# Attention score units in halves: a ring of four single PSUM banks in place of two double ones, with the order of the work searched anew

### Which function is being tuned?

```python
# L0 (self, then cross), masked; L1; L2 (one key head, window of 128); L3
energy = jnp.einsum('nqhd,nkhd->nhqk', q, k)
energy = jnp.where(mask == 0, jnp.float32(-1e+20), energy)
attn = jax.nn.softmax(energy / jnp.sqrt(jnp.float32(E)), axis=-1)
out = jnp.einsum('nhqk,nkhd->nqhd', attn, v).reshape(N, Sq, E)
...
x = _L0_xattn_ref(x, ctx_1024, ...)
x = _L1_xattn_ref(x, ctx_1024, ...)
x = _L2_xattn_ref(x, ctx_1024, ctx_1024, ...)
x = _L3_xattn_ref(x, ctx_1024, ctx_1024, ...)
```

### What does the change do?

The four unit banks are the same memory, now as four buffers of one bank each, each with its own semaphore. TensorE fills a bank with one tile of a unit (a query tile of the maxima, a key tile of the exponentials), signals, and goes on to the next bank of the ring. VectorE reduces each half with an instruction of its own, ScalarE takes the exponentials of each half with one of its own, and both count their halves. Each half waits only for the half that used its bank four halves earlier, and weighing waits for the exponentials of the tile that it reads. The order of the steps in the chains, of the setup steps, and the interleaving string ORDER are new as a whole; the steps are the same.

```diff
--- before.py
+++ after.py
@@ -70,8 +70,9 @@
     _n += AT[_name][1]
 VALUE_BIASES = ["bv_l1", "bv_l2", "bv_l3"]
 
-UNIT_BUFS = 2
+UNIT_BUFS = 4
 PROB_BUFS = 4
+OUTS = 2
 WORK = 2
 QUERY_STACKS = 2
 KEY_STACKS = 3
@@ -82,27 +83,27 @@
 MIXES = 4
 
 CHAIN = (
-    "self.loadxt self.ksplit self.q self.qsplit self.max0 self.max3 self.max2 self.max1 self.pieces0 self.max4 "
...
+    "self.loadxt self.ksplit self.q self.qsplit self.max0 self.max3 self.max1 self.max2 self.pieces0 self.max4 "
...
@@ -117,45 +118,45 @@
 
 
 SETUP_STEPS = (
-    "par0 par1 fold wo_self par4 wo_cross columns_l1 par5 par6 turn_wo par8 par7 row_l2 par3 columns_l3 par2 row_l1 "
-    "row_l3 turn_bo bg wg "
+    "par0 par1 fold par5 wo_self wo_cross columns_l1 turn_wo par6 par7 par4 row_l2 columns_l3 row_l1 row_l3 turn_bo "
...
-    "0AAAAss0As00AA1AAABsBABss00A000B21000B10001ss0B000B0B11B0s010B00sBA010001010sB0C0111010C110s111C01s0"
...
+    "0AssA1AsA000sssAA1AsA000B00BA000B00AB1021s0B000B02BB0A001s0s0011B1B0000110001110110s00A1111s1B010CA0"
...
@@ -319,8 +320,8 @@
         wo_turned = summed[2]
         band = wo_turned
 
-        unit_psum = [ps(f"unit{i}", [P, T, 2, S]) for i in range(UNIT_BUFS)]
-        out_psum = [ps(f"out{a}", [P, 2, S]) for a in range(2)]
+        unit_psum = [ps(f"unit{i}", [P, 2, S]) for i in range(UNIT_BUFS)]
+        out_psum = [ps(f"out{a}", [P, 2, S]) for a in range(OUTS)]
         work_psum = [ps(f"work{i}", [P, 2, S]) for i in range(WORK)]
 
 
@@ -391,18 +392,19 @@
         def scaled(b, l):
             return quarter(b, l, 0)
 
-        def wait_free_unit(pe, key):
-
-            n = UNIT_NO.place[key] % UNIT_BUFS
-            before = UNIT_NO.earlier(key, UNIT_BUFS)
-            if before and before[2][:3] == "max":
-                pe.wait_ge(maxed, MAX_NO.upto(before))
-            elif before:
-                pe.wait_ge(exped, EXP_NO.upto(before))
-            return unit_psum[n], unit_filled[n]
-
-        def wait_full_unit(eng, key):
-            n = UNIT_NO.place[key]
+        def wait_free_unit(pe, key, half):
+
+            n = T * UNIT_NO.place[key] + half
+            if n >= UNIT_BUFS:
+                before, part = UNIT_NO.keys[(n - UNIT_BUFS) // T], (n - UNIT_BUFS) % T
+                if before[2][:3] == "max":
+                    pe.wait_ge(maxed, T * MAX_NO.place[before] + part + 1)
+                else:
+                    pe.wait_ge(exped, T * EXP_NO.place[before] + part + 1)
+            return unit_psum[n % UNIT_BUFS], unit_filled[n % UNIT_BUFS]
+
+        def wait_full_unit(eng, key, half):
+            n = T * UNIT_NO.place[key] + half
             eng.wait_ge(unit_filled[n % UNIT_BUFS], n // UNIT_BUFS + 1)
             return unit_psum[n % UNIT_BUFS]
 
@@ -664,7 +666,7 @@
                         n = PIECES_NO.place[key]
                         a = int(step[-1])
                         half = HALF_NO.place[b, l, f"max{4 * a}"] % HALVES
-                        pool.wait_ge(maxed, max(MAX_NO.upto((b, l, f"max{4 * a + k}")) for k in range(4)))
+                        pool.wait_ge(maxed, T * max(MAX_NO.upto((b, l, f"max{4 * a + k}")) for k in range(4)))
                         if n >= HALVES:
 
                             wait_full_work(pool, tuple(PIECES_NO.earlier(key, HALVES)[:2])
@@ -731,13 +733,13 @@
                     s = b % SLOTS
                     if step[:3] == "exp":
                         n = EXP_NO.place[key]
-                        bank = wait_full_unit(act, key)
-
                         before = EXP_NO.earlier(key, PROB_BUFS)
                         if before:
                             act.wait_ge(weighed, WEIGH_NO.upto(before[:2] + (f"weigh{int(before[2][3:]) // 2}",)))
-                        a_.activation(probs[:, n % PROB_BUFS, :, :, 0:width(l)], bank[:, :, :, 0:width(l)], ACT.Exp,
-                                      scale=SCALE[l]).then_inc(exped, 1)
+                        for k in range(T):
+                            bank = wait_full_unit(act, key, k)
+                            a_.activation(probs[:, n % PROB_BUFS, k, :, 0:width(l)], bank[:, :, 0:width(l)], ACT.Exp,
+                                          scale=SCALE[l]).then_inc(exped, 1)
                     elif step in ("turn0", "turn1"):
                         n = TURN_NO.place[key]
                         bank, taken = wait_full_work(act, key)
@@ -747,10 +749,10 @@
                     elif step == "out0":
                         wait_hidden_free(act, key)
                         act.wait_ge(weighed, WEIGH_NO.upto((b, l, "weigh1")))
-                        a_.copy(out_t(b, l)[:, 0:2, :], out_psum[0][:]).then_inc(out_taken, 1)
+                        a_.copy(out_t(b, l)[:, 0:2, :], out_psum[OUT_NO.place[key] % OUTS][:]).then_inc(out_taken, 1)
                     elif step == "out1":
                         act.wait_ge(weighed, WEIGH_NO.upto((b, l, "weigh3")))
-                        a_.copy(out_t(b, l)[:, 2:4, :], out_psum[1][:]).then_inc(out_taken, 1)
+                        a_.copy(out_t(b, l)[:, 2:4, :], out_psum[OUT_NO.place[key] % OUTS][:]).then_inc(out_taken, 1)
                     elif step in ("ksplit", "qsplit"):
                         high(key)
                     elif step in ("lnT", "lnqT"):
@@ -792,7 +794,7 @@
                 v.memset(values[s][:], 1.0)
                 v.memset(values_l2[s][:], 1.0)
                 v.memset(key_l2[s][ROWS:P, :, :], 1.0)
-            for a in range(2):
+            for a in range(OUTS):
                 v.memset(out_psum[a][:], 0.0)
             v.memset(max_pieces[:], 0.0)
             v.memset(ones, 1.0)
@@ -950,9 +952,10 @@
 
                             last = HALF_NO.earlier(key, HALVES)
                             dve.wait_ge(max_cut, PIECES_NO.upto(last[:2] + (f"pieces{int(last[2][3:]) // 4}",)))
-                        bank = wait_full_unit(dve, key)
-                        v.tensor_reduce(neg_max[:, n % HALVES, :, 2 * (u % 4):2 * (u % 4) + 2], bank[:, :, :, 0:width(l)],
-                                        AX.X, ALU.max, negate=True).then_inc(maxed, 1)
+                        for t in range(T):
+                            bank = wait_full_unit(dve, key, t)
+                            v.tensor_reduce(neg_max[:, n % HALVES, t, 2 * (u % 4):2 * (u % 4) + 2], bank[:, :, 0:width(l)],
+                                            AX.X, ALU.max, negate=True).then_inc(maxed, 1)
                     elif step in ("ksplit", "qsplit"):
                         low(key)
                     elif step == "ctxln":
@@ -1098,20 +1101,20 @@
                     pe.wait_ge(queries_placed, 96 * QSPLIT_NO.upto((b, l, "qsplit")))
                     if l in ("self", "cross"):
                         pe.wait_ge(negs, NEG_NO.upto((b, "self", "inputs" if l == "self" else "negc")))
-                bank, filled = wait_free_unit(pe, key)
                 queries, keys = query_buffer(b, l), key_buffer(b, l)
                 masked = neg[l][b % SLOTS] if l in neg else None
                 n = width(l)
                 for t in range(T):
+                    bank, filled = wait_free_unit(pe, key, t)
                     if masked is not None:
-                        pe.matmul(bank[:, t, :, 0:n], ident_b[:], twice(masked[:, t, 0:n], n),
+                        pe.matmul(bank[:, :, 0:n], ident_b[:], twice(masked[:, t, 0:n], n),
                                   start=True, stop=False)
                     for i in range(2):
                         h = 2 * u + i
-                        last = pe.matmul(bank[:, t, i, 0:n], queries[0:ROWS, h, t * P:(t + 1) * P],
+                        last = pe.matmul(bank[:, i, 0:n], queries[0:ROWS, h, t * P:(t + 1) * P],
                                          keys[0:ROWS, 0 if l == "l2" else h, columns(l, t)],
                                          start=masked is None, stop=masked is None or i == 1)
-                last.then_inc(filled, 1)
+                    last.then_inc(filled, 1)
 
             def scores_for_exp(key):
 
@@ -1122,24 +1125,24 @@
                 if u % 4 == 0:
                     n = TURN_NO.place[b, l, f"turn{u // 4}"]
                     pe.wait_ge(max_placed[n % 2], 16 * (n // 2 + 1))
-                bank, filled = wait_free_unit(pe, key)
                 queries, keys = query_buffer(b, l), key_buffer(b, l)
                 masked = neg[l][b % SLOTS] if l in neg else None
                 n = width(l)
                 for k in range(T):
+                    bank, filled = wait_free_unit(pe, key, k)
                     if l == "l2":
-                        pe.matmul(bank[:, k, :, 0:n], ident_b[:], twice(masked[:, k, 0:n], n),
+                        pe.matmul(bank[:, :, 0:n], ident_b[:], twice(masked[:, k, 0:n], n),
                                   start=True, stop=False)
                     elif masked is not None:
                         for t in range(T):
```

(64 more changed lines are left out.)

### What does the profiler show before the change?

One profiled execution on the slowest core, in us unless ns is written; L12 is line 12 of the kernel. 1 busy time (PEld: TensorE's weight loads), 2 busy tenths in 40 slices (PEclk: granted clock), 3 DMA queues, 4 the chain that ended last, 5 costly groups with the idle time before them and its releaser, 6 DMA issues.

```text
span 2492.2 us, 49538 instructions
## 1 busy us (share of the span) xinstructions
PE 2363.5 (95%) x18862; PEld 1745.2 (70%) x18862; DVE 1568.9 (63%) x2673; ACT 1120.0 (45%) x1761; POOL 517.7 (21%) x1120
## 2 busy tenths in 40 slices
PE   6999999999998999999999999999999999999976
PEld 4777777777776676777767677777777677777654
DVE  6757576666757657466675676666665757576422
ACT  3344445544444535435353544444453544545422
POOL 4211113222212222121113122111222212121100
PEclk9999999999999999999999999999999999999987
DMA  7412122321211132212111331121222312211100
GB/s 214 149 39 61 41 64 63 92 64 51 70 49 48 50 83 67 71 53 70 44 53 53 92 85 50 40 74 53 66 71 60 79 48 62 57 49 40 39 18 22
DMA packets 164233, 159.13 MB, mean 64 GB/s; under 512 B 17824, under 2 KB 162720, under 8 KB 162976
## 3 DMA queue, kind: packets, MB, share of 16 engines
q1 hardware_dynamic: 164000, 155.97, 22.9%
HBM read 35.71 MB, written 4.19 MB: 16 GB/s over the span
## 4 chain that ended last, share of the span: by engine, by line
PE 71%; issue 12%; DVE 8%; ACT 3%; DVEq 2%; POOL 2%; POOLq 1%; SPq 1%; DMA 1%; ACTq 0%
PE work L1078 17%; PE work L1069 13%; PE unit L1139 8%; PE out L1161 7%; PE unit L1111 7%; PE unit L1107 5%; PE unit L1135 4%; DVE neg_max L954 4%; PE work L1060 3%; PE work L1276 2%; ACT probs L739 1%; PE unit L1131 1%; PE work L1306 1%; DVE hidden_t L974 1%; DVEq L873 1%
## 5 line engine op out<-in xcount | busy, mean ns | idle before, releaser
L954 DVE TENSOR_REDUCE neg_max<-unit 128x4 f32<-128x1024 f32 (+1 forms) x640 | 727.2, 1163 | 286.6 <-PE unit L1111 281.5
L739 ACT ACTIVATE probs<-unit 128x1024 f32<-128x1024 f32 (+1 forms) x640 | 606.8, 980 | 474.1 <-PE unit L1139 471.2
L1078 PE MATMUL work<-par,hidden_t 128*128 128x256 f32 x1792 | 416.8, 382 | 5.3 <-ACT hidden_t L694 2.2
L1111 PE MATMUL unit<-key_stack,query_stack 96*128 96x256 bf16 x2048 | 350.8, 276 | 23.1 <-issue 8.2
L1078 PEld LDWEIGHTS work<-par,hidden_t 128*128 128x128 f32 x1792 | 332.1, 190 | 55.3 <-ACT hidden_t L694 4.8
L1139 PE MATMUL unit<-query_stack,key_stack 99*128 99x256 bf16 x2048 | 345.7, 276 | 11.0 <-ACT probs L739 4.3
L1069 PE MATMUL work<-tok_t,par 128*128 128x256 f32 x1408 | 335.6, 386 | 3.0 <-ACT tok_t L694 1.9
L1111 PEld LDWEIGHTS unit<-key_stack,query_stack 96*128 96x128 bf16 x2048 | 191.9, 99 | 142.4 <-DVE neg_max L954 23.1
L1069 PEld LDWEIGHTS work<-tok_t,par 128*128 128x128 f32 x1408 | 260.8, 193 | 40.8 <-ACT tok_t L694 4.5
L1161 PE MATMUL out<-probs,values 128*17 128x256 f32 x4096 | 269.2, 386 | 1.2 <-ACT probs L739 1.1
L1139 PEld LDWEIGHTS unit<-query_stack,key_stack 99*128 99x128 bf16 x2048 | 192.5, 98 | 73.9 <-ACT probs L739 14.6
(11 more groups left out here) (163 smaller groups left out, 3293.7 us busy)
## 6 DMA issues: line engine op xcount, KB each, us to landing
query_stack<-query_pieces SPq DMA_DIRECT2D x480, 128.0 KB, 2.4
key_stack<-key_pieces SPq DMA_DIRECT2D x384, 128.0 KB, 2.4
tok_t<-in_x_features SPq DMA_DIRECT2D x16, 256.0 KB, 2.7
c_in<-in_ctx SPq DMA_DIRECT2D x16, 256.0 KB, 3.0
ctx_t<-in_ctx_features SPq DMA_DIRECT2D x16, 256.0 KB, 3.0
x_in<-in_x SPq DMA_DIRECT2D x16, 256.0 KB, 3.2
m_in<-in_mask_self SPq DMA_DIRECT2D x16, 256.0 KB, 3.1
m_in<-in_mask_cross SPq DMA_DIRECT2D x16, 256.0 KB, 3.1
```

Source lines behind the costliest of these rows:

```text
L739: a_.activation(probs[:, n % PROB_BUFS, :, :, 0:width(l)], bank[:, :, :, 0:width(l)], ACT.Exp, scale=SCALE[l]).then_inc(exped, 1)
L954: v.tensor_reduce(neg_max[:, n % HALVES, :, 2 * (u % 4):2 * (u % 4) + 2], bank[:, :, :, 0:width(l)], AX.X, ALU.max, negate=True).then_inc( ...
L1078: last = pe.matmul(bank[:, t, :], src[:, t * P:(t + 1) * P], weight, start=(n == 0), stop=(n == len(parts) - 1))
L1111: last = pe.matmul(bank[:, t, i, 0:n], queries[0:ROWS, h, t * P:(t + 1) * P], keys[0:ROWS, 0 if l == "l2" else h, columns(l, t)], start=ma ...
```

### What were the times without the change?

| what | value |
|---|---|
| time, median of 3 runs | 2492.68 us (2490.92 to 2495.97) |
| profiled execution: its own time, its span | 2494.33 us, 2492.2 us |
| granted TensorE clock, mean | 0.983 |
| TensorE busy (matmuls) | 2363.5 us, 95% |
| VectorE busy | 1568.9 us, 63% |
| ScalarE busy | 1120.0 us, 45% |
| GpSimd busy | 517.7 us, 21% |
| VectorE maxima (L954), 640 instructions | 727.2 us |
| ScalarE exponentials (L739), 640 instructions | 606.8 us |

### What happened to the run time?

The edit saved 1.5% of the run time.

| | before | after |
|---|---|---|
| time, median | 2492.39 us (2490.92 to 2495.97) | 2455.34 us (2454.12 to 2456.20) |
| ratio, 95% interval | | 0.9849 [0.9832, 0.9866] |
| span of the profiled execution | 2492.2 us | 2452.6 us |
| TensorE busy, rest of the span | 2363.5, 128.7 us | 2348.5, 104.1 us |
| waits of TensorE's matmuls for a reader to free a unit bank, all lines summed | 24.2 us in 64 | 7.1 us in 23 |

The account below looks back on a forecast made before the run. The prediction took TensorE to bound the kernel wherever the change acts. Its terms summed as 2492.7 - 12 (banks free earlier) + 3 (added instructions) = 2483.7 us, stated as 2483, range 2463 to 2504 us.

Parts of the forecast that it names:

- 12 us from banks that come free earlier: TensorE's waits for unit banks: banks return after half a reduction or exponential, so two thirds of 18.1 us go, 12 us.
- 3 us for the added instructions: All engines: 640 more reductions, added exponentials and 1280 more TensorE places with a wait or signal cost 3 us on the path.
- a few us either way: TensorE's other waits: the new order of steps moves them by a few us either way, entered as nothing in the sum.
- What bounds the kernel: TensorE in the two middle stretches: busy 968.99 and 971.47 of 1000 us each, leaving 59.5 us idle to win.
- the 18.1 us of the four largest waits: TensorE waiting for a unit bank to come free, 7.4 + 4.3 + 3.8 + 2.6 us over the whole run.
- The 50 ns of VectorE for each added instruction: VectorE's reductions: some 50 ns each does not shrink with size, so 640 more cost about 30 us, mainly off the path.
- The rival: TensorE's stream: waits between halves cost 10 ns for each of 1280, plus later layer norms, giving 2503 us; chance of slower 0.27.

### Why the prediction had the direction and missed the size

The prediction said 2483 us, 9.7 us faster: 12 us from banks that come free earlier, less 3 us for the added instructions, and a few us either way from the new order. The kernel took 2455.3 us, below the range of 2463 to 2504 us.

**The main cause is the finer ring, and it is larger than its booked waits.** In place of two buffers of two banks that are filled and given back whole, four buffers of one bank are handed over half a unit at a time. With the halves alone, in the old order, the kernel took 2470.3 us against 2494.5 (ratio 0.9903 [0.9888, 0.9918]), so they carry 24 of the 37 us. The new order on top of them carries the other 13 to 15 us. The new order alone, with whole units, took 2568.4 us: it is a gain only on the ring of halves. The 2470.3 us lie inside the range; it is the order's share that took the kernel below it.

**What bounds the kernel was read rightly.** TensorE was busy 97% of the middle of the run before the change and nearly 98% after it, and the gain came from its idle time and from its short stops.

**The step that failed first: the 12 us, taken from the 18.1 us of the four largest waits of TensorE's matmuls on unit banks.** Two thirds of these waits were to go, and about two thirds went: with the halves alone they came to 6.6 us. But the time fell by 24 us, so the waits of matmuls were the wrong measure. A score matmul of 256 columns is drawn 272 ns long while the next one starts 110 ns after it, so up to 0.16 us of a stop hides in what looks like busy time. The weight loads of the units, drawn 98 ns long, show more of such stops: they waited 84.2 us for the readers of units before the change, where the matmuls waited 24.2 us. With the halves alone the profiled span fell by 24.4 us, 15.1 us of it idle time and 9.3 us busy time, with not one matmul fewer. The whole change took 24.6 us of idle and 15.0 us of busy time. The full size shows only in the distances from the start of one matmul to the start of the next: those from a unit to the next unit or from other work into a unit came to 278.0 us before and to 239.1 us with the halves alone, 38.9 us less, and 16.9 us came back between the halves of units. The Trainium skill, Perfetto Trace Analysis, Identifying the Most-Contended Engine, also holds busy time to be a poor measure: "matmul busy % (`TensorMatrix` occupancy) is not a good measure of how close you are to roofline"; beside the share of the peak rate that is reached it points to the busy share of weight loads, and that rose here, from 70% to 71% of the span.

**The mechanism was half of it.** The prediction argued only that a bank comes back earlier. The other side is worth more: a reader starts on the first half while TensorE fills the second. In the old order, with the doubled instructions and neither side early, the kernel took 2512.2 us; the early start brought it to 2485.9, and the early release on top of it to 2470.3 us. Taken away one at a time, each side costs too: with the early release alone the kernel took 2493.0 us, with the early start alone 2485.9. Hence some 23 to 26 us for the early start and 16 to 19 us for the early release, 42 us together where 12 were forecast; each is good to a few us.

**The second step that failed: 3 us for the added instructions.** The split by itself cost 19.5 us (2512.2 against 2492.7 us, ratio 1.0090 [1.0066, 1.0114]), although it adds no matmul and its readers idle a third of the time and more. The 50 ns of VectorE for each added instruction were nearly right: a lone unit holds VectorE 1.29 instead of 1.23 us, and ScalarE 1.08 instead of 1.02 us. The error was to take this for work off the path. Every unit is handed over at least 0.06 us later, 1280 times, 77 us in all, and the exponentials begin another 0.05 us later after the last matmul of their unit. TensorE waits for these readers: its weight loads waited 120.4 instead of 84.2 us. The traces say where the cost stands. With neither side early the span is 17.6 us longer, and 15.1 us of it lie where TensorE goes into a unit and needs its banks back, 0.8 us in the middle of the 1280 units, where the new signals and waits are. So the cost is that of the later handover, and hardly that of the added signals; how it divides between VectorE and ScalarE is open. The errors had opposite signs, 42 us gained for 12 and 19.5 us lost for 3, and so it is luck that the sum of the halves, 22 to 24 us gained, was nearer to the forecast than the parts.

**The third step: "a few us either way" for the order.** It is worth -13 to -15 us on the halves and +74 us on whole units. So one can't price an order apart from the ring that it was searched for. One part of its gain could be taken back: its weigh steps stand back to back 109 times instead of 53, and 53 pairs taken apart cost 19.6 us (2474.9 us). Some 11 us of that is what each run of weigh steps costs TensorE in place, 0.09 us to go in and 0.12 us to come out. The pairs are no recipe, though: put into the old order (104 of them), they saved 6.7 us of weighing and made the kernel 22 us slower. TensorE waited longer in it for exponentials (weight loads of weighing 13.1 instead of 6.9 us) and for banks (85.2 instead of 72.0 us), which is part of the loss and not shown to be all. Where the other 8 or 9 us of the pairs lie, and what the new setup order is worth (TensorE idled 11.4 instead of 20.5 us in the first 60 us), stays open.

**The rival did not happen.** It had the breaks between halves disturb TensorE's stream by 10 us and more, for a time of 2503 us. From the last matmul of the first half to the first of the second TensorE took 134.9 us before and 135.7 us with neither side early, 0.8 us more over 1280 breaks. A cost of the split exists, 19.5 us, and by itself would have given 2512 us; the two early sides more than repay it. The finer wait of weighing was in all kernels with halves and was not tried apart.

### What carries over to other kernels?

When one engine fills buffers and others empty them, price four things apart: the split's own cost, the earlier start, the earlier release, and the order that the finer ring allows. Size the gain not by the waits of matmuls, which cover the short stops. Those of the weight loads show where the stops are (but fell by 12 us for a gain of 24); the distances from one matmul's start to the next, summed by what stands on either side, add up to the span and say how much there is. And treat an off-path engine's extra 0.06 us as on the path wherever a handover to the bounding engine waits for it.

### What did the runs show of the hardware that was not expected?

- A run of weigh steps costs TensorE 0.12 us at its end and 0.09 us at its start: 16 matmuls of 17 weight columns in four column groups take 0.99 us to the next kind of work, 32 take 1.86 us. The Trainium skill, TensorEngine Tiling (Array Packing), Key Properties, says that changing the tiling mode drains TensorE; by that rule a cost at each change is to be expected, and the 0.12 us at the exit and the 0.09 us at the entry (a start 0.20 us after a unit's last matmul instead of 0.11) agree with it.
- A second half behind the first costs VectorE and ScalarE alike 0.06 us (1.29 against 1.23 us, 1.08 against 1.02 us), though one half alone is drawn 680 and 597 ns long: the ends of successive instructions overlap. Twice the duration of one would have said 0.14 and 0.17 us.
- The signal and the wait in the middle of 1280 units cost TensorE's stream 0.8 us in all (134.9 and 135.7 us from half to half).
- An exponential that waits for TensorE began 0.31 us after the start of the last matmul in the kernel before and 0.36 to 0.37 us with halves, while VectorE's maxima stayed at 0.31 us.
